# Routing tables in PSUM, two normalisations on VectorE, one routing begun before the experts

**Profiler page.** The page is one execution under the profiler, slowest core; times in us unless marked ns, Lnnn a source line. Parts: engine busy times, 40 slices in busy tenths (PEclk is TensorE's granted clock), DMA queues, the critical chain, the costliest instruction groups (busy, mean ns, idle before and its releaser), DMA issues.

```text
span 177.3 us, 2933 instructions
## 1 busy us (share of the span) xinstructions
PE 161.1 (91%) x781; PEld 131.3 (74%) x781; DVE 148.9 (84%) x385; ACT 135.4 (76%) x255; POOL 61.1 (34%) x68
## 2 busy tenths in 40 slices
PE   0698999989987997699999999999999999999992
PEld 0586888878866884577688888888888888888860
DVE  2899766863899979979999999979999978889971
ACT  2137997998685758667799978889978789978852
POOL 3246595795899449287930000000000000000000
PEclk9999999999999999999999999999999999999999
DMA  6980000000000076000007601019310029210001
GB/s 183 390 338 0 0 4 0 2 0 4 0 2 0 7 254 221 0 0 2 0 12 259 207 16 47 0 46 302 134 40 21 0 52 328 101 59 0 2 0 59
DMA packets 6751, 13.71 MB, mean 77 GB/s; under 512 B 920, under 2 KB 1328, under 8 KB 6480
## 3 DMA queue, kind: packets, MB, share of 16 engines
q1 hardware_dynamic: 6736, 13.54, 22.3%
HBM read 12.42 MB, written 1.11 MB: 76 GB/s over the span
## 4 chain that ended last, share of the span: by engine, by line
PE 69%; DVE 17%; issue 5%; ACT 4%; POOL 2%; DMA 1%; DVEq 0%; ACTq 0%; POOLq 0%
PE bank L900 19%; PE bank L902 18%; PE bank L901 18%; PE bank L954 4%; DVE t_lo L849 3%; PE bank L941 2%; DVE stats L592 2%; DVE pt_sb L841 2%; DMA x_sb<-x 1%; PE bank L911 1%; DVE x_sb L646 1%; DVE is_top L677 1%; POOL rstd L350 1%; DVE chosen L677 1%; PE bank L997 1%
## 5 line engine op out<-in xcount | busy, mean ns | idle before, releaser
L539 ACT ACTIVATE p_sb<-bank,late_sb 128x512 f32<-128x512 f32 x72 | 49.2, 685 | 8.2 <-PE bank L902 7.3
L849 DVE TENSOR_TENSOR t_lo<-pt_sb,t_hi 128x512 fp32r<-128x512 f32 x64 | 46.8, 731 | 1.5 <-ACT t_hi L551 1.1
L551 ACT ACTIVATE t_hi<-pt_sb 128x512 fp32r<-128x512 f32 x64 | 40.1, 627 | 7.3 <-DVE pt_sb L841 7.2
L900 PE MATMUL bank<-t_hi,w_hi 128*128 128x512 f32 x72 | 29.6, 412 | 3.2 <-DVE t_lo L849 2.3
L900 PE MATMUL bank<-h_hi,w_hi 128*128 128x512 f32 x72 | 29.1, 404 | 0.0
L901 PE MATMUL bank<-h_lo,w_hi 128*128 128x512 f32 x72 | 28.5, 396 | 0.0
L902 PE MATMUL bank<-t_hi,w_lo 128*128 128x512 f32 x72 | 28.5, 396 | 0.0
L902 PE MATMUL bank<-h_hi,w_lo 128*128 128x512 f32 x72 | 28.4, 395 | 0.0
L901 PE MATMUL bank<-t_lo,w_hi 128*128 128x512 f32 x72 | 28.4, 394 | 0.0
L841 DVE TENSOR_TENSOR pt_sb<-p_sb,w_sb 128x512 f32<-128x512 f32 x32 | 22.1, 690 | 2.5 <-ACT p_sb L539 1.6
L841 DVE TENSOR_TENSOR pt_sb<-p_sb,wb_even 128x512 f32<-128x512 f32 x32 | 22.8, 711 | 1.7 <-ACT p_sb L539 1.7
(11 more groups left out here) (128 smaller groups left out, 277.9 us busy)
## 6 DMA issues: line engine op xcount, KB each, us to landing
wb_even<-wt_dram SPq DMA_DIRECT2D x16, 256.0 KB, 5.2
w_sb<-wt_dram SPq DMA_DIRECT2D x16, 256.0 KB, 4.7
w_sb<-w SPq DMA_DIRECT2D x2, 1152.0 KB, 8.2
x_sb<-x SPq DMA_DIRECT2D x4, 256.0 KB, 4.4
out<-x_sb SPq DMA_DIRECT2D x3, 256.0 KB, 2.0
early_sb<-early SPq DMA_DIRECT2D x1, 386.0 KB, 3.7
out<-x_sb SPq DMA_DIRECT2D x2, 128.0 KB, 1.7
late_sb<-late SPq DMA_DIRECT2D x1, 205.5 KB, 4.1
```

Source lines behind the costliest of these rows:

```text
L539: act.activation(act_sb[:, K % SL], hid_ps[K % AHEAD][:], ACT.Gelu, bias=b1[:, k // HC, k % HC:k % HC + 1]).then_inc(gelu_ready, 1)
L551: act.activation(t_hi[:, K % SL], src[:, K % SL], ACT.Copy).then_inc(t_hi_ready, 1)
L849: dve.tensor_tensor(t_lo[:, K % SL], src[:, K % SL], full(t_hi[:, K % SL]), ALU.subtract).then_inc(t_lo_ready, 1)
L900: pe.matmul(ps, lhs[0], rhs[0], start=start, stop=False)
```

**Starting point.**

| what | value |
|---|---|
| time, median of 3 | 179.2 us (179.05 to 179.26) |
| the profiled execution | 179.31 us, span 177.3 us |
| TensorE matmul busy | 161.1 us (91%) |
| VectorE busy | 148.9 us (84%) |
| ScalarE busy | 135.4 us (76%) |
| GpSimd busy | 61.1 us (34%) |
| granted TensorE clock | 1.00 in all 40 slices |

**Task.**

```python
mod = (silu(c) @ wmod)                      # sa, ca, ga, sb, cb, gb for each batch
h = layernorm(x) * (1 + ca) + sa
x = x + ga * (softmax(q k^T / sqrt(128)) v)             # q, k, v from h
h = layernorm(x) * (1 + cb) + sb
p = softmax(h @ router_w + router_b)                    # 8 experts
weights = p where p is one of its token's two largest, else 0
shared = gelu(h @ sw1 + sb1) @ sw2 + sb2                # 256 hidden
routed = sum_e weights[:, e] * (gelu(h @ rw1[e] + rb1[e]) @ rw2[e] + rb2[e])
out = x + gb * (shared + routed)
```

**Change tried.** Most small tables of the routing (`pr`, `pr_left`, `is_top`, the second `chosen`, `wt`, `er`, `lmax`) move from SBUF to free columns of the PSUM bank that holds the router's logits. TensorE therefore writes logits to that bank only after the previous batch's routing has ended (`wst_ready`). VectorE takes over, from GpSimd, the normalisation of batches 2 and 3 and the low parts `h2_lo` of both. Batch 1's router matmuls move behind `w_transposes(0)`; its logits, six of its 18 routing steps and batch 2's normalisation come on VectorE ahead of the last two residuals of the attention; its other steps go on from K = 0 on. Batches 2 and 3 get their transposes and logits at other steps, and GpSimd keeps `rsqrt_var` and the exponentials.

```diff
-    H2_LATE = ((B - 2, 1), (B - 1, 5))
-    LOGITS_LATE = ((B - 2, 4), (B - 1, 8))
+    H2_LATE = ((B - 2, 1), (B - 1, 26))
+    LOGITS_LATE = ((B - 2, 14), (B - 1, 33))
+    NORM2_LAST = 20
+    H2_LO_LATE = ((B - 2, 19), (B - 1, 35))
-    ROUTE_AT = (3, 0)
+    ROUTE_PASSAGE = 6
+    ROUTE_AT = 3
...
+        def in_q_bank(n, width, count):
+            o = (B + n) * T * E
+            t = q_ps[:, o:o + count * width]
+            return t.rearrange("p (n w) -> p n w", n=count)
+
+        pr = in_q_bank(0, E, T)
+        pr_left = in_q_bank(1, E, T)
+        is_top = in_q_bank(2, E, T)
+        chosen = (chosen_first, in_q_bank(3, E, T))
+        wt = in_q_bank(4, E, T)
+        er = in_q_bank(5, T, 1)[:, 0]
+        lmax = in_q_bank(6, T, B)
...
# GpSimd
-            norm2(B - 2)
-            norm2(B - 1)
             for b in range(2, B):
-                h2_split_lo(b)
+                rsqrt_var(1, b, var_eps2_ready, rstd2_ready)
+            for b in range(2, B):
                 router_exp(b)
...
# ScalarE
-                    if i == 1 and u == U - 1:
-                        h2_make(1)
...
-                if u == U - 3:
-                    h2_make(0)
                 if u >= 2:
                     c_evict(u - 2)
+                if u in (U - 3, U - 1):
+                    h2_make((u - U + 3) // HB)
...
+            weight_rows(0)
             router_exp(1)
-            weight_rows(0)
...
# VectorE
+            def norm2(b, t):
+                if t == 0:
+                    dve.wait_ge(rstd2_ready, b + 1)
+                    dve.wait_ge(n2_transposed, b)
+                i = dve.tensor_scalar(n2_sb[:, t], x1_sb[:, b, t], mv[:, 1, b, t, 0:1], rstd[:, 1, b, t:t + 1], ALU.subtract, ALU.mult)
+                if t == T - 1:
+                    i.then_inc(n2_ready, 1)
+
+            def h2_split_lo(b):
+                dve.wait_ge(h2_hi_ready, b + 1)
+                dve.tensor_tensor(h2_lo[:, b], h2[:, b % 2], full(h2_hi[:, b]), ALU.subtract).then_inc(h2_lo_ready, 1)
...
-                if u == U:
-                    router_logits(1)
...
+            router_logits(1)
+            route = router_steps(1)
+            route_on(ROUTE_PASSAGE)
+            for t in range(T):
+                norm2(2, t)
             row_sums(U - 2)
             row_sums(U - 1)
             residual(U - 2)
...
                 if b + 1 < B:
-                    if k == ROUTE_AT[b > 0]:
+                    if b and k == ROUTE_AT:
                         route = router_steps(b + 1)
-                    if k >= ROUTE_AT[b > 0]:
+                    if b == 0 or k >= ROUTE_AT:
                         next(route, None)
...
-                    if k >= ROUTE_AT[b > 0] and (b == 0 or k < 5):
+                    if b and k >= ROUTE_AT:
                         next(route, None)
...
+                if NORM2_LAST <= K < NORM2_LAST + T:
+                    norm2(B - 1, K - NORM2_LAST)
+                for late, when in H2_LO_LATE:
+                    if K == when:
+                        h2_split_lo(late)
...
# TensorE
                 if b == 0:
                     pe.wait_ge(q_lo_ready, B + 1)
+                else:
+                    pe.wait_ge(wst_ready, b)
...
-                if u == U:
-                    router(1)
...
+                if u >= 2:
+                    context(u - 2)
                 if u in (U - 3, U - 1):
                     n2_transposes((u - U + 3) // HB)
-                if u >= 2:
-                    context(u - 2)
...
             w_transposes(0)
+            router(1)
             hidden(0)
             hidden(1)
             project_out(U - 2)
```

More of the change, by code:

```diff
@@ L140, in adaln_attention_moe @@
         lg = sb("lg", [P, B, T, E])
-        lmax = sb("lmax", [P, B, T])
         le = sb("le", [P, B, T, E])
         ex = sb("ex", [P, B, T, E])
[L144 to L152, removed]
+        es = sb("es", [P, T])[:]
+        top = sb("top", [P, T])[:]
+        first_of = sb("first_of", [P, T])[:]
+        chosen_first = sb("chosen_first", [P, T, E])[:]
         wst = sb("wst", [P, T, WHOLE + E])
@@ L683, in router_steps @@
                 dve.wait_ge(router_exp_ready, b + 1)
-                step(dve.tensor_reduce, es[:], ex[:, b], AX.X, ALU.add)
+                step(dve.tensor_reduce, es, ex[:, b], AX.X, ALU.add)
                 yield
-                step(dve.reciprocal, er[:], es[:])
+                step(dve.reciprocal, er, es)
                 yield
-                step(dve.tensor_tensor, pr[:], ex[:, b], by_token(er), ALU.mult)
+                step(dve.tensor_tensor, pr, ex[:, b], by_token(er), ALU.mult)
                 yield
                 for n, left in enumerate((pr, pr_left)):
-                    step(dve.tensor_reduce, top[:], left[:], AX.X, ALU.max)
+                    step(dve.tensor_reduce, top, left, AX.X, ALU.max)
                     yield
-                    step(dve.tensor_tensor, is_top[:], left[:], by_token(top), ALU.is_ge)
+                    step(dve.tensor_tensor, is_top, left, by_token(top), ALU.is_ge)
                     yield
-                    step(dve.tensor_tensor, is_top[:], is_top[:], order[:, None].to_broadcast([P, T, E]), ALU.mult)
+                    step(dve.tensor_tensor, is_top, is_top, order[:, None].to_broadcast([P, T, E]), ALU.mult)
                     yield
-                    step(dve.tensor_reduce, first_of[:], is_top[:], AX.X, ALU.max)
+                    step(dve.tensor_reduce, first_of, is_top, AX.X, ALU.max)
                     yield
-                    step(dve.tensor_tensor, chosen[:, n], is_top[:], by_token(first_of), ALU.is_equal)
+                    step(dve.tensor_tensor, chosen[n], is_top, by_token(first_of), ALU.is_equal)
                     yield
                     if n == 0:
-                        step(dve.scalar_tensor_tensor, pr_left[:], chosen[:, 0], -2.0, pr[:], ALU.mult, ALU.add)
+                        step(dve.scalar_tensor_tensor, pr_left, chosen[0], -2.0, pr, ALU.mult, ALU.add)
                         yield
-                step(dve.tensor_tensor, chosen[:, 0], chosen[:, 0], chosen[:, 1], ALU.add)
+                step(dve.tensor_tensor, chosen[0], chosen[0], chosen[1], ALU.add)
                 yield
-                step(dve.tensor_tensor, wt[:], chosen[:, 0], pr[:], ALU.mult)
+                step(dve.tensor_tensor, wt, chosen[0], pr, ALU.mult)
                 yield
@@ L710, in router_steps @@
                     dve.wait_ge(wst_transposed, b)
-                step(dve.tensor_copy, wst[:, :, 0:E].bitcast(F32R), wt[:])
+                step(dve.tensor_copy, wst[:, :, 0:E].bitcast(F32R), wt)
                 yield
-                dve.tensor_copy(wst[:, :, 64:64 + E].bitcast(F32R), wt[:])
-                step(dve.tensor_copy, wst[:, :, WHOLE:WHOLE + E], wt[:])
+                dve.tensor_copy(wst[:, :, 64:64 + E].bitcast(F32R), wt)
+                step(dve.tensor_copy, wst[:, :, WHOLE:WHOLE + E], wt)
                 assert count[0] == ROUTE_STEPS * (b + 1)
-                dve.tensor_tensor(wst[:, :, 32:32 + E].bitcast(F32R), wt[:], wst[:, :, 0:E], ALU.subtract).then_inc(wst_ready, 1)
+                dve.tensor_tensor(wst[:, :, 32:32 + E].bitcast(F32R), wt, wst[:, :, 0:E], ALU.subtract).then_inc(wst_ready, 1)
                 yield
@@ L974, in n2_transposes @@
                 if b >= 2:
-                    pe.wait_ge(wt_t_ready, 1)
+                    pe.wait_ge(wt_t_ready, b - 1)
+                if b == B - 1:
+                    pe.wait_ge(out_ready, 1)
                 for t in range(T):
@@ L990, in w_transposes @@
                 pe.wait_ge(wst_ready, b + 1)
-                pe.wait_ge(h2_ready, B - 2 if b == 0 else B)
+                pe.wait_ge(h2_ready, min(b + 2, B))
                 if b:
```

**Effect.** Change in run time: -2.5%.

The kernel after the change takes 174.84 us (174.76 to 174.98) against 179.23 us before (179.05 to 179.27): a ratio of 0.9747, with a 95% interval of 0.9719 to 0.9776. That is 4.4 us less. The prediction was 177.8 us with a range of 176.2 to 179.5 us, so the direction was right and the size was three times too small.

The account below looks back on a forecast made before the run. The prediction took TensorE as the limit from about 90 us on, with gains only where it waits. Its terms, -2.0 + 0.0 + 0.5 + 0.1 = -1.4 us, gave 177.8 us, range 176.2 to 179.5 us.

Parts of the forecast that it names:

- TensorE sets the pace from about 90 us on, so only its waits can be gained: From about 90 us to the end TensorE is never idle; no matmul is removed, so only its waits can shrink.
- VectorE's stretched passes cost the first experts 2.0 us: From 66 to 74 us TensorE waits 2.59 us for VectorE passes stretched beside GpSimd; 2.0 us expected back.
- The chain gains 1.0 us, and the router matmuls moved behind it take that back: At the passage, PSUM tables save about 1.0 us of batch 0's routing; batch 1's router matmuls, 0.96 us, cancel it.
- Logits, six steps and the normalisation ahead of the last residuals delay the first weighed step by 0.5 us: On VectorE before the last residuals, this added work delays the first weighed step by some 0.5 us.
- Three more VectorE passes in batch 1 cost 0.1 us: In batch 1 VectorE gets about 2.1 us more work against some 3 us free, costing about 0.1 us.

**Why the prediction had the direction right and the size too small.**

The main cause of the measured gain of 4.4 us is that batch 0's routing chain on VectorE no longer holds up TensorE at the passage from attention to experts, by its own end or by the row maximum behind its steps: the first hidden product starts 3.16 us earlier. With both the routing tables in SBUF and the attention context behind the transposes again, and the rest of the change kept, the kernel took 177.95 us at a granted clock of 1.00 and 179.2 to 179.4 us in the executions with a lower one, against 174.84 us with the whole change. The second cause is that GpSimd's passes are out of VectorE's way in the first experts. With only the normalisations and low parts given back to GpSimd it took 176.92 us. Along the span, which is 4.5 us shorter, this shows as 1.71 us at the second accumulating step (the 3.16 us less 1.45 us that are lost on the way there), 2.06 us from there to the fourth, and about 0.7 us in the rest of batch 0's experts.

**TensorE sets the pace from about 90 us on, so only its waits can be gained.** This was right. It was busy 10.00 of 10.00 us from 110 to 120 us before and after. But between 74 and 90 us, which the sum left out, it was idle 0.46 us before and 0.00 after; this is part of the 0.7 us.

**VectorE's stretched passes cost the first experts 2.0 us.** This was right. Between the second and the fourth accumulating step the kernel after gains 2.06 us, and with the passes back on GpSimd the same 2.06 us were lost between the same steps. The low split beside GpSimd's pass took 1.66 us there, and 0.68 us in the seven after it. That this kernel as a whole lost 2.08 us is partly luck: 0.54 us were won ahead of these steps and 0.6 us lost in batch 1.

**The chain gains 1.0 us, and the router matmuls moved behind it take that back.** This is the step that failed, in both of its terms. The chain's last part, from its second `chosen` to the last write of `wst`, shrank from 5.42 to 1.18 us, and with what came ahead of it, its end moved by 5.35 us. The prediction read one stretched step (1.21 us) and stopped; the next steps of the same rows of the timeline took 0.65, 0.65, 0.77, 0.77 and 1.31 us for work that takes 0.19. Once the chain ends before TensorE asks for it, moving the router matmuls (0.96 us) behind the transposes of weights costs nothing: these transposes start 4.01 us earlier, and the first hidden product, which has the router matmuls ahead of it in both kernels, starts 3.16 us earlier, where the prediction had no difference. With the tables put in PSUM in the kernel before, the router matmuls behind the chain and the later logits and routings that this needs, it got 1.8 us faster; 0.92 us of that stood at the second accumulating step, so the matmuls didn't cancel the gain there either.

**The order of context and transposes was left out of the sum.** In the kernel before TensorE waited 0.52 and 0.83 us for normalised batches that it had to transpose, and in the kernel after it does not. With the old order alone put back a wait of 0.78 us returned and the time rose by 0.35 us, hardly more than the 0.26 us by which the kernel before differed between the two sets of runs. With the tables alone put back it rose by 0.93 us. With both put back 3.1 us are lost at full clock. They aren't independent, for a reason that the traces show. With PSUM tables the chain ends before TensorE asks for it in either order. With the new order GpSimd happens to be idle (0.75 us) while the chain's last steps run, so with SBUF tables too they took 0.18 us each and the chain ended in time; what was lost there came from two earlier steps, of 0.69 and 0.65 us, that held back the attention's last row maximum by 1.26 us. An experiment that undoes only one of two such parts at a time would call both minor.

**Logits, six steps and the normalisation ahead of the last residuals delay the first weighed step by 0.5 us.** The mechanism was right and the size was off: between the first hidden product and K = 1's accumulation 1.45 us of the earlier start are given back (-3.16 to -1.71). The costly item isn't the routing steps. VectorE stood idle 1.14 us for GpSimd's `rstd` and then normalised for 1.12 us, with the residual behind. With the normalisation moved behind that residual the kernel took 173.50 us, 1.34 us less.

**Three more VectorE passes in batch 1 cost 0.1 us.** Nothing in the runs contradicts it, and none tried it alone: TensorE is idle 0.06 us from 105 to 110 us in the kernel after, and not from 110 to 160 us.

What holds VectorE is told by operands. In the routing of the kernel before, steps with two SBUF inputs and copies from SBUF to SBUF last until GpSimd's pass ends (0.65 to 1.31 us), and the same steps with one operand in PSUM take 0.18 to 0.20 us beside the same passes. The Trainium skill, page "SBUF — State Buffer", section "Who interferes with whom", states that a VectorE instruction with two SBUF inputs contends with a GpSimd instruction that reads SBUF, that copies and `tensor_scalar` in two-port modes contend too, and that one with at most one SBUF input outside those modes does not. The traces agree on all three: `chosen<-chosen` 1.21 us, the SBUF copy into `wst` 0.77 us, the copy from PSUM into `wst` 0.19 us. They depart from the first in one place, where the measurement decides: beside GpSimd's exponential of 5.91 us, which reads SBUF, VectorE's splits with two SBUF inputs took 0.68 us.

What stays open: the three further passes in batch 1 were not tried by themselves, nor was ScalarE's new order of the weight rows and batch 1's exponential, nor the later logits without the tables. About 0.25 us of the 0.7 us in the rest of batch 0's experts has no named wait. And the runs give no sum of independent parts for the 4.4 us, because the tables and the order overlap.

**What to carry to other kernels.**

Where VectorE runs a chain of small dependent steps beside large GpSimd passes, sum the whole chain's stretch in the timeline, and not one step of it; keeping one operand of each step in PSUM takes the chain out of GpSimd's way, at the price that the PSUM bank must be free of other writes meanwhile (here logits had to come later). When two parts of a change serve the same wait, put both back in one run as well as each alone, since single ones here showed 1.3 us of at least 3.1. Ahead of work that the next stage waits for, don't queue an operation whose own input is still a microsecond away.

**What the runs showed of the hardware.**

- A GpSimd pass holds a VectorE step with two SBUF inputs, or a copy from SBUF to SBUF, until it ends. Steps on 128x32 elements that take 0.19 us alone took 0.65 to 0.77 us beside passes of 0.73 us, and 1.31 us beside one of 1.27 us. Not every GpSimd instruction does this: GpSimd's exponential of 5.91 us, started at 75.94 us in the kernel before, ran beside low splits of 0.68 us.
- The granted clock of TensorE fell after a wait of 2.30 us at the passage, in the profiled execution of the kernel with tables and context both back. It was 0.92 from 58 to 60 us, 0.50 from 60 to 62 us, which is the lower level of 1.2 GHz, 0.73 in the next window, and 1.00 again from 64 us on. Of that kernel's eight executions compared, five had a mean clock of 0.986 to 0.990 and took 1.0 to 1.5 us more than the three with 1.00; only one of the five was profiled, so that the clock fell at the same place in the others is not shown. In the kernel before the wait was 1.42 us and the clock stayed at 1.00.
